# Another order of the seven products of a group, in a transformer block on eight cores

## The chip, the cores and the metric

The kernel runs on the eight cores of one Trainium2 chip. Each core handles 1,024 of the 8,192 tokens and reads all weights; no core waits for another. The metric is the device time of the slowest core, in microseconds (us).

PE is TensorE (matmuls), DVE is VectorE, ACT is ScalarE, POOL is GpSimd and SP is SyncE; POOL and SP only issue DMAs here.

## The reference

```python
x = hidden_states                                  # (4, 2048, 4096), float32
x = x + 0.5 * ffn(layernorm(x))                    # same weights in both ffn
x = x + attn(layernorm(x))
x = x + 0.5 * ffn(layernorm(x))

def ffn(x):                                        # w12 (8192, 4096), w3 (4096, 4096)
    x1, x2 = split(x @ w12.T + b12)
    return (silu(x1) * x2) @ w3.T + b3

def attn(x):                                       # 32 query heads, 8 key/value heads, D = 128
    q, k, v = rope(x @ Wq), rope(x @ Wk), x @ Wv
    # scores between the 32 + 32 (repeated) heads of one token, softmax over heads
    return (softmax(q k.T / sqrt(D)) @ v) @ Wo
```

## The kernel before

Every large product is tiled in **groups**, numbered G = 0 to 135. A group makes two blocks of 128 output rows for all 1,024 tokens, over a contraction of 4,096. Split in halves of rows, contraction and tokens, that is a 2 by 2 by 2 product, and the kernel does it by a scheme of Strassen's kind with 7 half-size products in place of 8. Each of the seven is 16 matmuls of 128x128 by 128x512 (`t_mms`).

The activations stand in SBUF as seven **slabs** of [128, 16, 512] bf16: 0, 1, 4 and 5 (buffers T0 and T1, called **planes** when they are stored to and loaded from DRAM tensor `xp`), and 2, 3 and 6 (buffer Y), which are sums: slab 2 = 4 + 5, slab 3 = 2 + 1, slab 6 = 2 + 0 (`v_sums`). `ORDER` says which slab stands at which of the seven positions (pos) of a group.

The weights of a group are four **blocks** of 1 MB in float32, loaded by SP into a ring `wst` of six slots (`f_sync`): blocks 0 and 1 of a group early (`early(G)`), blocks 2 and 3 one group ahead, when the combination at pos 5 of the group before has been made. ACT casts single blocks (`s_cast`), DVE adds or subtracts two (`v_combo`); each result is one of six slots of `wcb`. Both run `LAG` = 4 products ahead of what they evict. `f_vector` is DVE's program: one step for each product, with the combination for four products later first, and then `v_post`, the work on the result just finished. `turned` puts the result's work first in the last group of a phase.

The seven results go into four PSUM banks of 2 KB: two positions share a bank, the second accumulating on what stands there, so the bank's first content must have been read (copied by ACT, or added by DVE to a running sum in `sbuf`) before the later product starts. pos 4 and pos 6 share such a bank; the add that reads it is DVE's step of pos 4.

The phases, each a run of groups:

- groups 0 to 31 (**AM**), 88 to 119 (**CM**): the hidden products of a feed-forward, w12; kind "M"
- 32 to 47 (**AP**), 120 to 135 (**CP**): its second product, w3; kind "P"
- 48 to 71 (**QQ**): keys, values, queries; kind "Q"; then the attention (`t_attention`, `v_attention`, `s_attention`, 16 blocks of 64 tokens with three more steps in its pipeline)
- 72 to 87 (**OO**): the product with Wo; kind "P"

At each change of phase all slabs are replaced (`v_transition`). Ahead of AP and CP the planes come from DRAM but for their last row (index 15), which the last group makes itself (`v_post`, `v_hidden_end`; semaphore `vs` counts them, `t_after_hidden` waits for them). Ahead of AM, QQ and CM stands a layer norm: matmuls with ones sum the columns, slabs 5 and 4 are centred (`v_center`), and the factor 1/sigma is made late (`v_rsigma`), spread by four small matmuls (`t_spread`) and used in `v_post`. In AP and OO the sums are taken along the way (`t_stats_group`, which waits for `v_planes` on DVE).

SP runs its loads in the order of its program. At the first group of AP and CP it waits for the last plane before it goes on to the next group's weights:

```python
                if index(G) == 0 and PHASE[G] in (AP, CP):
                    sy.wait_ge(pl[4], PL[PHASE[G]])
```

Of the kernel before, what the change touches and what calls it, by code (L numbers as in the profile page):

```python
# [18 lines left out]
LAG = 4  # L19
# [12 lines left out]
ORDER = (1, 0, 5, 4, 2, 3, 6)  # L32
# [12 lines left out]


SCB = [0]
for _g in range(136):

    SCB.append(SCB[-1] + (3 if _g in (0, 32, 48, 72, 88, 120) else 2))  # L50

# [17 lines left out]

def VP(G, n):  # L70

    return VBASE[G] + n
# [61 lines left out]
def build_program():  # L134
# [47 lines left out]
    QUAD = ((0, 1), (1, 0), (1, 1), (0, 0))  # L182
# [3 lines left out]
    with st:  # L186
# [79 lines left out]
        PLANE = {0: 0, 1: 1, 4: 2, 5: 3}  # L266

# [83 lines left out]
        def g_store_hidden(g, ph):  # L351
# [11 lines left out]
            for n, sl in enumerate((1, 0, 5, 4)):  # L363
                g.wait_ge(pd, 7 * Gl + n + 1)
                g.dma_start(out=slab[sl][:, 0:15, :], in_=xp[PLANE[sl], :, 0:15, :]
                            ).then_inc(pl[sl], 16)

        def g_results(g, ph):
# [30 lines left out]
            if ph == OO:  # L399
                g.wait_ge(mav, 16)  # L400
                for n in range(4):
                    g.wait_ge(xrs[n], 16 * 16)
            else:
                g.wait_ge(vs, 32 if ph == AP else 64)
                g.wait_ge(ax, 1 if ph == AP else 2)
                g.wait_ge(pl[4], PL[ph])
# [5 lines left out]
            for G in range(first(ph), last(ph) + 1):  # L412
                ln = has_ln(G)
                if ln and is_last(G):
                    done = 32 * (15 if ph == AP else 30)
                    g.wait_ge(pd, 7 * G + 1)
                    load_plane(1, 0)
                    g.wait_ge(pd, 7 * G + 2)
                    load_plane(0, 0)
                    g.wait_ge(ls[1], done)  # L420
                    load_plane(1, 1)
                    store(G, 0)
                    g.wait_ge(pd, 7 * G + 3)
                    load_plane(5, 0)
                    load_plane(5, 1)
                    g.wait_ge(ls[0], done)
                    load_plane(0, 1)
                    store(G, 1)
                    g.wait_ge(pd, 7 * G + 4)
                    load_plane(4, 0)  # L430
                    load_plane(4, 1)
                    store(G, 2)
                    store(G, 3)
# [18 lines left out]
        def g_qkv(g):  # L452
            for G in range(first(QQ), last(QQ) + 1):
                top, bot = heads(G)
                if is_last(G):

                    def tile(n, pos):
                        g.wait_ge(pd, 7 * G + pos + 1)
                        for lo, hi in ((0, 15), (16, 31), (32, 48)):
                            g.dma_start(out=atile(n)[:, lo:hi, :], in_=qkvD[n, :, lo:hi, :]  # L460
                                        ).then_inc(atl[n], 16)

                    def second(r, h):
                        g.dma_start(out=qkvD[4:, :, h, :].rearrange("n p t -> p n t"),
                                    in_=x4[:, r, 512:].rearrange("p (n t) -> p n t", t=128)
# [4 lines left out]
                    tile(0, 4)  # L470
                    tile(1, 5)
                    g.wait_ge(vp, VP(G, 8))
                    second(0, top)
                    second(1, bot)
                    tile(2, 6)
                    tile(3, 6)
# [13 lines left out]
        def g_attention(g):  # L490
            for i in (0, 1):
                g.wait_ge(qst[i], 16 * 24)
            for n in range(4, 8):
                g.wait_ge(mvt, 2 * (n - 4) + 2)
                g.dma_start(out=atile(n), in_=qkvD[n]).then_inc(atl[n % 4], 16)
# [14 lines left out]
        def f_sync(sy):  # L510
# [9 lines left out]
            def early(G):  # L520

                if G >= 2:
                    sy.wait_ge(cd, 5 * (G - 2) + 5)
# [5 lines left out]
            for G in range(NG):  # L529
                if G == 0:  # L530
                    sy.wait_ge(lx[4], 32)
                if G >= 1:

                    sy.wait_ge(cd, 5 * (G - 1) + 4)
                    sy.wait_ge(ca, 2 * (G - 1) + 1)
# [20 lines left out]
        def t_ready(t, G, pos):  # L556
            ph = PHASE[G]
            if pos < 2:
                t.wait_ge(ca, 2 * G + pos + 1)
# [876 lines left out]
```

## Time and profile before

| | |
|---|---|
| median of 3 runs | 3584.45 us (3580.11 to 4005.34) |
| the profiled execution | 3581.13 us |
| its span on the slowest core | 3579.6 us; the eight cores 3572.0 to 3579.6 us |
| PE busy | 3440.3 us (96%) |
| DVE busy | 2769.5 us (77%) |
| ACT busy | 1090.3 us (30%) |
| bytes moved | 770.26 MB, 215 GB/s over the span |

A busy time is the sum over an engine's instructions without their overlap. A matmul's row gives when it ran in the pipeline, so sixteen of them in a row take 3.45 us, as the starts of the next rows show. The cores agree within 8 us, so one core's timeline stands for all. The profiled execution is 1.5 us longer than its span.

### The profile page before, as it was taken

The page shows a single profiled execution, that of the slowest core. Times are in us where ns is not written, and L with a number is a line of the kernel's source. Part 1 is how long each engine was busy: PE and PEld are TensorE (multiplying, and loading weights), DVE is VectorE, ACT ScalarE, POOL GpSimd, SP SyncE. Part 2 cuts the span into 40 slices and gives each one's busy share as a digit, 9 for nine tenths or more (in the row PEclk, how much of TensorE's full clock was granted, in tenths as well). Part 3 has the DMA queues.
Part 4 walks back from the last instruction along what each step waited for, and adds up shares of the span by engine and source line. Part 5 has one row for each costly group of instructions (what it writes and reads, how often), then busy time and mean ns, then how long its engine had stood idle before and what let it go on. Part 6 is the DMA issues. An engine that isn't in the chain of part 4 may idle for free.

```text
span 3579.6 us, 48061 instructions; the slowest of 8 cores (3572.0 to 3579.6 us)
## 1 busy us (share of the span) xinstructions
PE 3440.3 (96%) x16360; PEld 1545.5 (43%) x16360; DVE 2769.5 (77%) x2592; ACT 1090.3 (30%) x1211; POOL 413.5 (12%) x735
## 2 busy tenths in 40 slices
PE   5999999999999989999997999989999999989999
PEld 1444444443444434444444444434444444434444
DVE  3887787777878787777777878778788778787776
ACT  4222222222444431221225333432222222223332
POOL 1000000000222210000001222210000000011111
PEclk8999999999999999999995999999999999999999
DMA  9566666667888866655655587874554554578775
GB/s 186 158 180 188 190 176 184 197 179 240 275 262 279 272 237 213 208 189 188 206 188 200 204 276 266 285 266 171 197 180 173 200 182 174 194 260 283 268 251 181
DMA packets 138782, 770.26 MB, mean 215 GB/s; under 512 B 20843, under 2 KB 29040, under 8 KB 66352
## 3 DMA queue, kind: packets, MB, share of 16 engines
q1 hardware_dynamic: 78624, 570.51, 48.0%
q0 software_dynamic: 59920, 196.69, 17.9%
q8 instruction: 135, 2.21, 0.2%
q14 instruction: 103, 0.84, 0.1%
HBM read 681.44 MB, written 94.11 MB: 217 GB/s over the span
## 4 chain that ended last, share of the span: by engine, by line
PE 88%; DMA 4%; DVE 4%; issue 3%; ACT 1%; POOL 0%; DVEq 0%; another core or an unknown queue 0%; ACTq 0%; POOLq 0%
PE ps L580 86%; DMA T<-xp 3%; DMA T<-xT 1%; DVE Y L1051 1%; DVE wcb L1032 1%; PE ps L587 1%; ACT T L986 0%; DVE tmp L1067 0%; PE ps_s L738 0%; POOL T L348 0%; PE ps_o L771 0%; ACT Y L828 0%; DVE smb L1321 0%; PE ps L607 0%; DMA outT<-xr 0%
## 5 line engine op out<-in xcount | busy, mean ns | idle before, releaser
L580 PE MATMUL ps<-T,wcb 128*128 128x512 bf16 x8704 | 1930.1, 381 | 26.9 <-DMA T<-xp 18.5
L1032 DVE TENSOR_TENSOR wcb<-wst 128x2048 bf16<-128x2048 f32 x680 | 1544.8, 2285 | 12.5 <-DMA wst<-w_t 11.4
L580 PE MATMUL ps<-Y,wcb 128*128 128x512 bf16 x6528 | 1438.8, 380 | 27.6 <-DVE Y L1051 25.7
L580 PEld LDWEIGHTS ps<-T,wcb 128*128 128x128 bf16 x8704 | 849.2, 98 | 1073.8 <-issue 75.5
L580 PEld LDWEIGHTS ps<-Y,wcb 128*128 128x128 bf16 x6528 | 638.3, 98 | 806.3 <-issue 43.5
L905 ACT ACTIVATE sbuf<-ps 128x512 f32<-128x512 f32 x278 | 165.4, 595 | 1726.3 <-PE ps L580 1632.8
L793 ACT ACTIVATE wcb<-wst 128x2048 bf16<-128x2048 f32 x272 | 517.4, 1903 | 97.5 <-PE ps L580 48.4
L1157 DVE TENSOR_TENSOR sbuf<-sbuf,ps 128x512 f32<-128x512 f32 x130 | 89.4, 688 | 263.7 <-PE ps L580 263.7
L1139 DVE TENSOR_TENSOR sbuf<-sbuf,ps 128x512 f32<-128x512 f32 x136 | 93.4, 687 | 194.6 <-PE ps L580 194.6
L879 ACT ACTIVATE lnw<-xr 128x512 bf16<-128x512 f32 x120 | 75.3, 627 | 348.5 <-DVE xr L1207 188.8
L1161 DVE TENSOR_TENSOR sbuf<-sbuf,ps 128x512 f32<-128x512 f32 x136 | 93.4, 687 | 93.8 <-PE ps L580 93.7
L355 POOL DMA_DIRECT2D xp<-x x30 | 16.2, 541 | 1173.4 <-DVE x L1179 1173.4
L1119 DVE TENSOR_TENSOR sbuf<-sbuf 128x512 f32<-128x512 f32 x136 | 93.6, 688 | 71.6 <-ACT sbuf L905 71.5
L855 ACT ACTIVATE xr<-xr,b3h 128x512 f32<-128x512 f32 x128 | 90.6, 713 | 49.0 <-DMA xr<-x2T 47.2
L1125 DVE TENSOR_TENSOR sbuf<-sbuf,ps 128x512 f32<-128x512 f32 x136 | 92.6, 681 | 7.8 <-ACT rb L815 7.4
L1189 DVE TENSOR_TENSOR sbuf<-sbuf,ps 128x512 f32<-128x512 f32 x136 | 92.6, 681 | 2.1 <-PE ps L580 1.9
L887 ACT ACTIVATE lnw<-lnw 128x512 bf16<-128x512 bf16 x120 | 75.7, 631 | 17.7 <-ACT lnw L879 0.4
L391 POOL DMA_DIRECT2D xp<-lnw x120 | 64.3, 540 | 104.3 <-DVE lnw L1234 99.8
L479 POOL DMA_DIRECT2D qkvD<-x x23 | 20.4, 888 | 477.3 <-DVE x L1182 462.8
L923 ACT ACTIVATE gb<-tmp,b12sb 128x512 bf16<-128x512 f32 x64 | 46.2, 723 | 41.4 <-DVE tmp L1127 41.4
L380 POOL DMA_DIRECT2D outT<-xr x64 | 34.7, 543 | 206.6 <-DVE xr L1210 179.1
L587 PE MATMUL ps<-T,ones 128*32 128x512 bf16 x64 | 23.6, 512 | 33.3 <-DMA T<-xT 33.3
(105 smaller groups left out, 1404.6 us busy)
## 6 DMA issues: line engine op xcount, KB each, us to landing
wst<-w_t SPq DMA_DIRECT2D x384, 1024.0 KB, 10.6
wst<-wq_t SPq DMA_DIRECT2D x64, 1024.0 KB, 7.7
wst<-wo_t SPq DMA_DIRECT2D x64, 1024.0 KB, 11.9
xr<-xT POOLq DMA_DIRECT2D x64, 256.0 KB, 5.0
x1T<-xr POOLq DMA_DIRECT2D x64, 256.0 KB, 6.8
wst<-wk_t SPq DMA_DIRECT2D x16, 1024.0 KB, 9.2
wst<-wv_t SPq DMA_DIRECT2D x16, 1024.0 KB, 7.7
xr<-x1T POOLq DMA_DIRECT2D x64, 256.0 KB, 4.6
```

The costliest lines, as they stand in the source:

```text
L580: mm = t.matmul(bank(G, k), wcb[:, q % RING, c, :], slab[k][:, c, :], start=(c == 0 and pos in (0, 1, 4, 5)), stop=(c == 15), skip_group_c ...
L793: s.activation(wcb[:, q % RING], wblk(G, pos), AF.Copy).then_inc(ca, 1)
L855: s.activation(xr[:, n, :], xr[:, n, :], AF.Identity, bias=b3h[:, c:c + 1]).then_inc(ab, 1)
L887: s.activation(lnw[:, (4, 6, 5, 7)[n], :], lnq(G, n), AF.Square).then_inc(aq, 1)
L905: s.activation(sbuf[:, scol(G, pos), :], bank(G, ORDER[pos]), AF.Copy).then_inc(sc, 1)
L1032: v.tensor_tensor(wcb[:, q % RING], wblk(G, i0), wblk(G, i1), op).then_inc(cd, 1)
L1119: v.tensor_add(s4, s4, s3).then_inc(vp, 1)
L1125: v.tensor_sub(s3, s4, bank(G, 5)).then_inc(vp, 1)
L1139: v.tensor_sub(s4, s4, bank(G, 4)).then_inc(vp, 1)
L1157: v.tensor_add(s4, s4, bank(G, 2)).then_inc(vp, 1)
L1161: v.tensor_add(s4, s4, bank(G, 3)).then_inc(vp, 1)
L1189: v.tensor_add(s3, s3, bank(G, 6)).then_inc(vp, 1)
```

## The change

`ORDER` becomes (0, 5, 4, 1, 2, 3, 6) from (1, 0, 5, 4, 2, 3, 6). With it:

- Casts stand at pos 0 (block 1) and pos 3 (block 0); combinations at pos 1 (blocks 0 and 2), 2 (blocks 3 and 1), 4, 5, 6. Still two casts and five combinations.
- Planes are loaded in the order 0, 5, 4, 1, so the two that slab 2 needs come second and third.
- DVE's step ahead of the result of pos 4 now makes a combination (pos 1 of the next group) first; its step of pos 6 makes none.
- In the first group of a phase the running sum is made inside the transition (`v_add` between halves of `v_sum`), with one copy by ACT fewer.
- PE does the first two products of AP and CP up to row 15 and then finishes both after `vs` has its full count.
- At the start, group 0 does slab 5 and slab 1 among the statistics of the second half (order 5, 1, 0, 4). The spreading of 1/sigma moves behind the first product of the phase's second group.
- Ahead of the attention the second half of the tokens is taken first (`TILES`), so slabs 1 and 5 of OO are complete half way; their products stand in the last steps of the attention. DVE takes 2 of 4 evictions in the last three blocks (`ACTS`).
- SP's wait for the last plane at AP and CP is gone; at QQ and CM it waits for the last part of slab 1, now the last plane.

```diff
-ORDER = (1, 0, 5, 4, 2, 3, 6)
+ORDER = (0, 5, 4, 1, 2, 3, 6)
+CASTS = (0, 3)
+EARLY = (0, 72)
...
-    QUAD = ((0, 1), (1, 0), (1, 1), (0, 0))
+    QUAD = ((1, 0), (0, 1), (1, 1), (0, 0))
...
+        TILES = (4, 5, 6, 7, 0, 1, 2, 3)
+        ACTS = [3] * 13 + [2] * 3
...
                 if index(G) == 0 and PHASE[G] in PM:
-                    sy.wait_ge(pm[4], PM[PHASE[G]])
-                if index(G) == 0 and PHASE[G] in (AP, CP):
-                    sy.wait_ge(pl[4], PL[PHASE[G]])
+                    sy.wait_ge(pm[1], PM[PHASE[G]])
...
         def t_after_hidden(t, G):
...
+            most(0)
+            most(1)
+            t.wait_ge(vs, 32 * p)
+            t_mms(t, G, 0, 15, 16)
+            t.wait_ge(vp, VP(G - 1, 9))
+            t_mms(t, G, 1, 15, 16)
+            most(2)
+            t.wait_ge(ax, p)
+            t_mms(t, G, 2, 15, 16)
+            most(3)
+            t.wait_ge(vs, 32 * p - 1)
+            t_mms(t, G, 3, 15, 16)
...
-                if i == 0 and ph in LNN and pos == 6:
+                if i == 1 and ph in LNN and pos == 0:
                     t.wait_ge(rch, 3 * LNN[ph] + 3)
                     t_spread(t, tmp, 1, 1)
...
+            for p in range(4):
+                blocks(p)
+            t.wait_ge(ast, 1)
             t_spread(t, stf, 1, 0)
+            blocks(4)
+            blocks(5)
+            t_halves(t, 0, 1)
+            blocks(6)
+            t_ready(t, 0, 3)
+            for cg in range(4):
+                t.wait_ge(ts, cg + 1)
+                t_mms(t, 0, 3, 4 * cg, 4 * cg + 4)
+            blocks(7)
+            t.wait_ge(ast, 3)
+            t_spread(t, stf, 0, 0)
...
+        def v_slabs_ln(v, G):
+            ph = PHASE[G]
+            n = LNN[ph]
+            v_sums(v, ph, 2)
+            v_add(v, G, 1)
+            v_add(v, G, 2)
+            if n:
+                v.wait_ge(pm[1], PM[ph])
+            v_sums(v, ph, 3)
+            v_add(v, G, 4)
...
+            v_variance(v, n)
+            if n:
+                v.wait_ge(pm[0], PM[ph])
+            v_sum(v, ph, 6, 0)
+            v_add(v, G, 6)
+            v_sum(v, ph, 6, 1)
+            v_rsigma(v, n)
+            v_combo(v, 7 * G + 8)
+            v_combo(v, 7 * G + 9)
...
         def v_combo(v, q):
             G, pos = divmod(q, 7)
-            i0, i1, op = {2: (0, 2, ALU.add), 3: (3, 1, ALU.add), 4: (0, 1, ALU.add),
+            i0, i1, op = {1: (0, 2, ALU.add), 2: (3, 1, ALU.add), 4: (0, 1, ALU.add),
                           5: (3, 0, ALU.subtract), 6: (2, 1, ALU.subtract)}[pos]
...
         def v_post(v, G, pos):
...
+            if pos in (1, 2, 3, 4) and later:
+                v_add(v, G, {1: 1, 2: 2, 3: 4, 4: 6}[pos])
...
         def f_vector(v):
             v_first(v)
-            for pos in (0, 1):
-                v_post(v, 0, pos)
             ahead = 10
-            for q in range(6, NQ + LAG):
+            for q in range(LAG, NQ + LAG):
                 G, pos = divmod(q - LAG, 7)
-                turned = pos >= 5 and is_last(G)
-                if q % 7 >= 2 and q >= ahead and not turned:
+                due = q < NQ and q % 7 not in CASTS and q >= ahead
+                turned = pos == 5 and is_last(G)
+                if due and not turned:
                     v_combo(v, q)
                 v_post(v, G, pos)
-                if q % 7 >= 2 and turned and pos == 5:
+                if due and turned:
                     v_combo(v, q)
```

## Rows read from the trace of the kernel before

**Rows 1.** The page: PE's busy time, share of the span, instructions.
```profile
PE 3440.3 (96%) x16360; PEld 1545.5 (43%) x16360; DVE 2769.5 (77%) x2592; ACT 1090.3 (30%) x1211; POOL 413.5 (12%) x735
```

**Rows 2.** Busy time by engine in long stretches; last columns clock, DMA share, GB/s.
```profile
109.75:850.30 740.55, 740.55 (x3425) 335.43 (x3426) 598.86 (x558) 195.74 (x189) 33.83 (x63) 1.00 0.63 185
...
2450.00:3165.00 715.00, 715.00 (x3315) 324.14 (x3313) 575.88 (x535) 187.13 (x180) 33.76 (x63) 1.00 0.53 188
```

**Rows 3.** PE's waits over the span: total us, times, longest.
```profile
PE ps L587 <- DMA T<-xT: 33.3, 7, 20.6
...
PE ps L580 <- DVE Y L1051: 25.7, 17, 4.0
...
PE ps L580 <- DMA T<-xp: 18.5, 7, 5.0
...
PE ps L587 <- DVE lnw L1232: 10.7, 4, 5.2
```

**Rows 4.** Timeline of DVE in steady group 31: start us, us, work, [idle <-releaser].
```profile
839.14 4.49 DVE L1032 TENSOR_TENSOR wcb<-wst 128x2048 bf16<-128x2048 f32 x2
...
853.84 0.69 DVE L1157 TENSOR_TENSOR sbuf<-sbuf,ps 128x512 f32<-128x512 f32 x1 [2.10 <-PE ps L580]
```

**Rows 5.** A weight load issued at 2603.6, in the fourth stretch, us to landing.
```profile
DMA to landing us min/median/max: 6.9/6.9/6.9
```

**Rows 6.** Timelines of PE, then DVE, at the first transition.
```profile
135.27 13.98 PE L580 MATMUL ps<-T,wcb 128*128 128x512 bf16 x64
...
82.02 4.50 DVE L1041 TENSOR_TENSOR T<-T,mb 128x4096 bf16<-128x4096 bf16 x2
...
103.35 3.34 DVE L1067 RECIPROCAL tmp<-tmp 64x512 f32<-64x512 f32 x1
```

**Rows 7.** Timelines of PE, then DVE, after the first hidden product.
```profile
871.66 9.74 PE L580 MATMUL ps<-T,wcb 128*128 128x512 bf16 x32 [3.79 <-DMA T<-xp]
...
896.61 3.62 PE L580 MATMUL ps<-T,wcb 128*128 128x512 bf16 x16
...
905.41 0.61 PE L587 MATMUL ps<-lnw,ones 128*32 128x512 bf16 x2 [5.18 <-DVE lnw L1232]
...
870.10 4.49 DVE L1032 TENSOR_TENSOR wcb<-wst 128x2048 bf16<-128x2048 f32 x2 [4.02 <-DMA wst<-w_t]
...
877.04 4.49 DVE L1051 TENSOR_TENSOR Y<-T 128x4096 bf16<-128x4096 bf16 x2 [2.45 <-DMA T<-xp]
```

**Rows 8.** Us to landing of the weight load issued at 844.1.
```profile
DMA to landing us min/median/max: 25.7/25.7/25.7
```

**Rows 9.** Timelines of DVE, then PE, ahead of the query products.
```profile
1299.17 4.50 DVE L1041 TENSOR_TENSOR T<-T,mb 128x4096 bf16<-128x4096 bf16 x2 [3.97 <-DMA T<-xp]
...
1322.94 5.32 PE L580 MATMUL ps<-Y,wcb 128*128 128x512 bf16 x16 [4.03 <-DVE Y L1051]
...
1328.39 1.13 PE L607 MATMUL ps<-tmp,csel 32*128 32x512 f32 x4
...
1355.02 13.98 PE L580 MATMUL ps<-T,wcb 128*128 128x512 bf16 x64
```

**Rows 10.** Timelines of DVE, then PE, after the attention.
```profile
1965.35 8.90 DVE L1294 TENSOR_TENSOR T<-T 128x4096 bf16<-128x4096 bf16 x4 [1.04 <-ACT T L986]
...
1967.79 16.43 PE L580 MATMUL ps<-T,wcb 128*128 128x512 bf16 x64 [4.29 <-DVE T L1294]
```

**Rows 11.** Timelines of DVE, then PE, ahead of the second hidden product.
```profile
2392.94 4.50 DVE L1041 TENSOR_TENSOR T<-T,mb 128x4096 bf16<-128x4096 bf16 x2 [3.55 <-DMA T<-xp]
...
2450.32 13.98 PE L580 MATMUL ps<-T,wcb 128*128 128x512 bf16 x64
```

**Rows 12.** Timelines of PE, then DVE, after the second hidden product.
```profile
3234.25 13.98 PE L580 MATMUL ps<-T,wcb 128*128 128x512 bf16 x64
...
3183.42 4.49 DVE L1032 TENSOR_TENSOR wcb<-wst 128x2048 bf16<-128x2048 f32 x2 [2.30 <-DMA wst<-w_t]
...
3232.36 2.29 DVE L1032 TENSOR_TENSOR wcb<-wst 128x2048 bf16<-128x2048 f32 x1 [3.32 <-DMA wst<-w_t]
```

More of the change, by code:

```diff
@@ L67, in is_last, with done, copied, nsum @@
     return G == last(PHASE[G])
+FIRST = {1: 1, 2: 2, 4: 3, 6: 4, 3: 5, 5: 6}
 def VP(G, n):
-    return VBASE[G] + n
+    return VBASE[G] + (FIRST.get(n, n) if index(G) == 0 else n)
+def done(G, pos):
+    if G in EARLY and pos < 4:
+        return 7 * G + (3, 1, 4, 2)[pos]
+    return 7 * G + pos + 1
+def copied(G, pos):
+    return 2 * G + 1 + (1 - pos if G in EARLY else pos)
+def nsum(G, pos):
+    return 5 * G + {1: 1, 2: 2, 4: 3, 5: 4, 6: 5}[pos]
+def place(q):
+    G, pos = divmod(q, 7)
+    if G in EARLY and pos == 6:
+        return (q + 1) % RING
+    if G - 1 in EARLY and pos == 0:
+        return (q - 1) % RING
+    return q % RING
+def user_before(q):
+    return max(p for p in range(q) if place(p) == place(q))
 def mtile(G):
@@ L579, in t_mms @@
             for c in range(lo, hi):
-                mm = t.matmul(bank(G, k), wcb[:, q % RING, c, :], slab[k][:, c, :],
+                mm = t.matmul(bank(G, k), wcb[:, place(q), c, :], slab[k][:, c, :],
                               start=(c == 0 and pos in (0, 1, 4, 5)), stop=(c == 15),
@@ L628, in t_first, with blocks @@
-            for u in range(8):
-                block(u)
-            t.wait_ge(ast, 2)
-            t_spread(t, stf, 1, 0)
+            def blocks(p):
+                th = 1 - p // 4
+                t.wait_ge(lx[p], 32)
+                for u in (2 * p, 2 * p + 1):
+                    sl = RAW[u // 8 * 2 + u % 2][0]
+                    cg = u % 8 // 2
+                    for c in range(4):
+                        mm = t_stat(t, th, slab[sl][:, 4 * cg + c, :], u % 8 == 0 and c == 0,
+                                    u % 8 == 7 and c == 3)
+                    mm.then_inc(pst0, 1)
+                for u in (2 * p, 2 * p + 1):
+                    t.wait_ge(sq0, u + 1)
+                    for c in range(4):
+                        mm = t_stat(t, 2 + th, sqs(u)[:, 512 * c:512 * c + 512],
+                                    u % 8 == 0 and c == 0, u % 8 == 7 and c == 3)
+                    mm.then_inc(pst0, 1)
@@ L1007, in s_attention @@
                     s.wait_ge(mav, b + 1)
-                    for j in (0, 1, 2):
+                    if b == NB - 1:
+                        s_bank(s, first(OO), 1)
+                    for j in range(ACTS[b]):
                         evict_av(cp, b, j, sav)
@@ L1012, in f_scalar @@
             s_first(s)
-            for q in range(2, NQ + LAG):
-                if q < NQ and q % 7 < 2:
+            for q in range(4, NQ + LAG):
+                if q < NQ and q % 7 in CASTS:
                     s_cast(s, q)
```

508 lines of the change are left out of this document (252 added, 256 removed).

## The prediction

> **What bounds the kernel now.** I first read busy time: PE works 96% of the span [rows 1]. Then the long stretches inside phases: in the two shown PE is busy in every microsecond at the granted clock 1.00, 2.4 GHz [rows 2], and so it is in three more like them, 2,647 us in all. Nothing that moves work of DVE, ACT or SP can shorten those; the change can only make them longer. What is left are the 932 us around the start, the five changes of phase and the attention. PE's waits [rows 3] name four causes: x and planes arriving, the slab sums on DVE, and the layer norm's planes. They come to 88 us, and the longest single one is the first 20.6 us for x, which the change leaves. So the whole stake is some 2% of the time, and each change of phase must be read by itself. The question in each is where DVE's chain of slab sums ends, since PE's last product of the first group needs the last half slab.
>
> Prices, all from rows: a combination is 2.2 us (a pair takes 4.4, each starting before the one before it has quite ended) and a small add 0.6, or 0.7 when it needs its forerunner [rows 4]; a pair of half-slab operations 4.4 [rows 7, 9]; the reciprocal 3.3 [rows 6]; the spreading 1.1 [rows 9]. Sixteen matmuls are 3.45 us and a group 24.2 (112 in a stretch of rows 2: 740.55 us for 3,425 recorded ones).
>
> **Inside the phases.** Same matmuls, five combinations, two casts. What is new is a combination ahead of the add of pos 4, and PE cannot start pos 6 before that add has emptied the bank. In group 31 that add starts 2.10 us after DVE ran dry [rows 4]. Now the combination fills that gap. Counted from the group's start T: the result of pos 3 is evicted by T+15.3, the combination ends at T+17.5, the add at T+18.2, and pos 6 starts at T+20.7. It needs weight block 2 of the next group by T+17.8. SP issues it when the combination for pos 5 is done, about T+6 (the combination formerly made at pos 6 no longer stands ahead; it was done at T+7 in group 31 [rows 4]), and such a load lands in 6.9 us [rows 5], so at T+13. In phases with a layer norm DVE is some 2.5 us later and it still fits. Cost 0; if a load took 5 us more, each group would lose the excess.
>
> **Start (AM).** The change saves one product behind the last x, but puts the product of slab 1 between the last two blocks of statistics. At 47.95 such a product took 5.15 us, on a clock between its levels [rows 6]. I take 4.3 us; behind it wait the last column sums, their copy by ACT, the last square, the spreading and the mean. So the centring of slab 4 starts near 85.5, not at 82.0 [rows 6] (bounds 83.4 and 86.5). From there, DVE: centring 4.4, sums 4.4, two adds 1.4, sums 4.4, add 0.6, variance 1.4, half sum 2.2, add 0.7, half sum 2.2 = 21.7; PE's last half product 1.8, then a group 24.2 with spreading 1.1: group 2 would start 48.8 us after the centring. Two things come on top. (a) DVE has piled-up work behind the half sum: reciprocal and two combinations 7.7, the first group's results 5.6, two combinations 4.4, add 0.6, combination 2.2, three small steps 2.0, two 1.2, the new combination 2.2, add 0.7: 26.6 us; PE is at pos 6 after 1.8 + 3.45 + 1.1 + 5 x 3.45 = 23.6. A stall of 3.0 us that the old place of the combination did not have. (b) PE's halting before this makes it run the last product slowly, as in QQ, 5.32 us in place of 3.45 [rows 9]: 1.5 us. Group 2 at 85.5 + 48.8 + 3.0 + 1.5 = 138.8, against 135.3 [rows 6]: **+3.5** (-1 to +5).
>
> **After the hidden products (AP, CP).** The idea of the new order is that slab 2 is ready sooner: its planes come second and third. Before, its sum waited for the last plane and started at 877.04 [rows 7]. Now the wait moves. The combination made between the results of pos 5 and 6 of the last hidden group was of blocks 0 and 2; now it is of blocks 3 and 1. Block 3, issued at 844.1, landed 25.7 us later [rows 8], and DVE waited for it until 870.10 [rows 7], but then behind the last rows of the slabs. Now the result of pos 6 and the last row stand behind it. With the load issued 1 us earlier: 868.8, combination 871.0, two small steps 872.6, the gate on ACT 873.6, last row and its difference 875.0, combination 877.2. The sums start there, no sooner than before. Then 4.4 + 0.7 + 2.2 + 4.4 + 0.7 + 2.2 + 2.2 + 1.4 + 2.2 = 20.4: half sum at 897.6, PE's next group at 899.4, against 896.61 [rows 7]: 2.8 us late. Behind it PE waits for the statistics' planes until 905.41, 10.7 us after the last sum (877.04 + 17.6); the adds already made and two combinations in place make that 9.9. **+2** in AP (-4 to +4). In CP the same load held DVE until 3183.42 [rows 12], the same count gives 3.2 us, and group 121 then meets the combination ahead of the add while its load is slow: before, DVE waited 3.32 us to 3232.36 for it [rows 12]. I add 1.5: **+4.7** (-3 to +6).
>
> Of the wait that SP drops: it lets 2 MB of weights go 30 us sooner, beside the planes, and those are what the first sums need. Before, block 3 alone took 25.7 us beside them [rows 8], where a lone load takes 6.9 [rows 5]. I let the last plane land at 880 in place of 876.7. The sum for slab 3, its first user on DVE, comes at 884.4, so this costs nothing; and what it brings, casts sooner, nobody waited for. The Trainium skill (DMA: Bandwidth & Descriptors, Queues, rings and completion order) says that each DMA engine takes turns between the queues that have work, a packet at a time; an even share by that rule would bring the last plane to some 882, an estimate, and the sum would stay.
>
> **Ahead of QQ and CM.** The planes are re-ordered so that slabs 5 and 4 are in before slab 1. The centring of slab 4, at 1299.17 and 2392.94 on the wait for its plane [rows 9, 11], is no longer bound by it, but by DVE itself: the turned combination waits here too for block 3, some 2 and 3 us, and all behind it shifts. I get 1297.7 and 2392.6. With one combination more in the chain, 51.0 us to the next-but-one group, 1.5 for the slow product, and a stall of 0.6 (queries: no gate) or 3.0: 1350.8 and 2448.1, against 1355.02 and 2450.32 [rows 9, 11]: **-4.2** (-7 to -1) and **-2.2** (-6 to +1).
>
> **Attention and OO.** One combination stands ahead of it in place of three, 4.4 us sooner for DVE; but the store that the first normalization waits for now follows one more tile on POOL's queue. I keep 1.6. At the end two products (6.9 us) go into PE's gaps, yet DVE, not PE, sets the end: formerly from 1965.35 four differences 8.9 [rows 10], three sums 13.2, combination 2.2 = 24.4; now it starts 2.4 later, for the extra evictions and two differences among them, and needs 24.8. So it ends 2.4 + 0.4 - 1.6 = 1.2 late, and the statistics' wait after it is 0.8 shorter: **0** (-6 to +3). PE did its first 64 matmuls here in 16.43 us, 2.4 over the full-clock time, but beside DVE's chain, so a warmer clock is worth nothing.
>
> **Sum.** +3.5 + 2 - 4.2 + 0 - 2.2 + 4.7 = +3.8. Against the profiled execution's own 3581.1: **3585 us**. That execution is 3 us under the median of three.
>
> **Rivals.**
>
> *The new order pays* (0.30). If block 3 is in before it is asked for, the sums in AP start with the third plane, near 871.5, where PE's wait ended [rows 7]: 5.7 us sooner than I have it, and as much in CP, 11.4 in all. With the start at its lower bound, -1, and OO at -4, this gives 3565. For it: block 3 was issued beside planes whose order now differs, and DVE's order is tight only there. Against: it would need 16 us, from 844.1 to 860.1, and took 25.7 [rows 8].
>
> *The contention comes on top* (0.12). If the last plane lands after 884.4, that is 7.7 us later than it did, the sum for slab 3 waits, and this decides from there on. Two loads of 6.9 us in its way [rows 5] would do it. Each us beyond costs one, in AP and in CP; 4 us beyond give 3593.
>
> *The combination ahead of the add stalls PE in every group* (0.03), on the slower side: in 130 groups, once block 2 lands later than T+17.8. With 0.4 us each: +52, 3637. Against it are 5 us of room.
>
> *It does what it says, but to nobody* (0.10): all changes of phase stay within a microsecond, 3581.
>
> *The clock.* After its 3.79 us of idling in AP PE needed 9.74 us for 32 matmuls [rows 7], 2.7 over. Now it would idle 7 us after the second product. The Trainium skill (TensorE: Matmul & The Clock Gate, The HAM clock gate) has PE at 1.2 GHz once it has idled for long enough, until it has been busy again. Were three products slow, PE rather than DVE would end the group, about 3 us later in AP and in CP each: 3591 (0.05).
>
> **How the numbers follow.** My sum has 0.40. The terms' half-widths, taken as independent, give about 9 us around it; the range goes down to the paying order and up past contention and clock: 3564 to 3597. Outside lie some 0.2. A difference under 2% can't be told apart here by the verdict, 72 us, and only the stall in every group comes near it: faster 0.01, same 0.97, slower 0.02.
>
> **What would show it.** Right: DVE's wait for weights between the results of pos 5 and 6 of groups 31 and 119, ending near 869 and 3182; PE idle some 7 us after its first 30 matmuls of group 32; a wait of PE's pos 6 for the add of pos 4 in groups 1 and 89 of 3 us, and none in the stretches. Wrong: PE idle in a stretch; planes later than 884; the sums in AP starting near 871.

## The result and the profile after

The changed kernel takes **3592.5 us** (median of 11 runs, 3588.95 at the fastest) against 3584.45; the ratio is 1.0028, with a 95% interval of 1.0019 to 1.0038, so it is 10 us slower. I had forecast 3585, within 3564 to 3597. The profiled execution took 3590.75 us, 1.7 more than its span. Some executions of every kernel here take several per cent longer, with a lower granted clock on one half of the chip or both; all ratios and comparisons leave them out. The page gives PE more busy time than [rows 1], for the same matmuls; some of them now run at a lower clock.

```profile
PE 3449.7 (96%) x16360; PEld 1546.3 (43%) x16360; DVE 2779.3 (77%) x2595; ACT 1086.4 (30%) x1203; POOL 413.7 (12%) x735
```

The span of each core (us, then the mean granted clock) holds the first surprise. Before, the cores lay within 8 us. Now one core of each pair (0 and 1, 2 and 3, and so on) is 18 to 20 us longer than the other:

```profile
core 4: 3571.0 us, clock 0.982
core 5: 3589.1 us, clock 0.979
core 6: 3582.8 us, clock 0.979
core 7: 3564.4 us, clock 0.980
```

PE's waits over the span of core 5, the longest, answer to [rows 3]. Behind them stand DVE's waits for the weights of w12 and w3, before (core 3) and after (core 5); each has total us, times, longest:

```profile
PE ps L612 <- DVE sbuf L1228: 41.9, 14, 4.8
...
PE ps L619 <- DVE lnw L1342: 19.4, 15, 3.0
...
PE ps L612 <- DMA T<-xp: 1.3, 1, 1.3
```

```profile
DVE wcb L1032 <- DMA wst<-w_t: 11.4, 6, 4.0
...
DVE wcb L1116 <- DMA wst<-w_t: 61.1, 37, 7.2
```

The wait for planes has gone from 18.5 to 1.3 us, which is what the change was after. In its place PE waits 41.9 us for line 1228, the add that empties the bank of pos 4, and the slab sums, 25.7 us before, are down to 4.5. DVE's own waits for weights have gone from 11.4 us in 6 to 61.1 in 37.

To see where the time goes I lay the cores' timelines side by side. The marks are the starts of DVE's add of pos 4 in a group; each row is the us from one group's to another's.

| from, to | before, core 3 | after, core 5 | after, core 7 |
|---|---|---|---|
| start, 2 | 152.8 | 155.5 | 151.9 |
| 2, 30 (AM) | 676.9 | 676.5 | 676.5 |
| 30, 31 | 24.2 | **31.5** | 27.6 |
| 31, 33 | 69.2 | 63.2 | 63.1 |
| 33, 47 (AP) | 350.5 | **362.9** | 351.5 |
| 47, 50 | 99.0 | 92.5 | 91.9 |
| 50, 71 (QQ) | 507.6 | 507.6 | 507.6 |
| 71, 74 | 161.6 | 161.3 | 159.7 |
| 74, 86 (OO) | 300.4 | 300.0 | 303.1 |
| 86, 87 | 25.0 | **30.8** | 26.3 |
| 87, 90 | 100.6 | 94.5 | 93.7 |
| 90, 118 (CM) | 676.9 | 676.5 | 676.5 |
| 118, 119 | 24.2 | **30.1** | 29.1 |
| 119, 122 | 82.9 | 78.4 | 78.4 |
| 122, 135 (CP) | 314.3 | 314.3 | 314.1 |

Every change of phase became shorter, by 4.5 to 6.5 us in four of five. The last group ahead of three of them (31, 87, 119) became longer by about as much. AP lost 12 us on core 5; from the start of group 34 to that of 47 the four longer cores lost 3.5 to 12.1 us and the four others at most 1.5. Both losses have the same source: DVE waits for weight block 2. First group 31; DVE's timeline on core 5 (start, us, work, idle before it):

```profile
853.29 0.68 DVE L1264 TENSOR_TENSOR tmp<-ps,rb 128x512 f32<-128x512 f32 x1
861.22 2.29 DVE L1116 TENSOR_TENSOR wcb<-wst 128x2048 bf16<-128x2048 f32 x1 [7.25 <-DMA wst<-w_t]
863.43 0.68 DVE L1228 TENSOR_TENSOR sbuf<-sbuf,ps 128x512 f32<-128x512 f32 x1
...
870.17 2.29 DVE L1116 TENSOR_TENSOR wcb<-wst 128x2048 bf16<-128x2048 f32 x1 [3.09 <-DMA wst<-w_t]
...
878.23 4.49 DVE L1138 TENSOR_TENSOR Y<-T 128x4096 bf16<-128x4096 bf16 x2
```

The new combination ahead of the add waits 7.25 us for block 2. The add is done at 864.1, and PE, with the result of pos 5 long behind it, waits too (its timeline answers to [rows 7]):

```profile
852.35 7.07 PE L612 MATMUL ps<-Y,wcb 128*128 128x512 bf16 x32
864.26 6.16 PE L612 MATMUL ps<-Y,wcb 128*128 128x512 bf16 x16 [4.84 <-DVE sbuf L1228]
870.26 7.07 PE L612 MATMUL ps<-T,wcb 128*128 128x512 bf16 x32
878.11 3.61 PE L612 MATMUL ps<-T,wcb 128*128 128x512 bf16 x16 [0.79 <-ACT sbuf L970]
883.00 3.61 PE L612 MATMUL ps<-T,wcb 128*128 128x512 bf16 x16 [1.27 <-DMA T<-xp]
...
901.71 3.62 PE L612 MATMUL ps<-T,wcb 128*128 128x512 bf16 x16
908.23 0.39 PE L619 MATMUL ps<-lnw,ones 128*32 128x512 bf16 x2 [2.90 <-DVE lnw L1342]
```

The last product then takes 6.16 us where a product takes 3.45, at a granted clock of 0.58 (864.3 to 870.4): a stall of 4.84 costs 7.5 in all. Block 2 was issued at 844.9; the second pair of lines is the same block in the middle of AM:

```profile
L553 SPq DMA_DIRECT2D wst<-w_t x1: 327/327/327, 844.9 to 844.9; - x1
...
DMA to landing us min/median/max: 16.2/16.2/16.2
...
L553 SPq DMA_DIRECT2D wst<-w_t x1: 328/328/328, 506.5 to 506.5; - x1
...
DMA to landing us min/median/max: 6.8/6.8/6.8
```

At 506.5 it lands in 6.8 us. At 844.9 POOL's plane loads have begun, and it takes 16.2. The Trainium skill (DMA: Bandwidth & Descriptors, Queues, rings and completion order) has each DMA engine take turns, packet by packet, between the queues with work. The 2.4-fold time beside the planes agrees with a share of that kind and doesn't prove it.

In AP there are no planes to load, but PE's time in a stretch of 325 us is short by 10.5 on core 5 (first line) and by 0.9 on core 7 (second; columns as in [rows 2]):

```profile
935.00:1260.00 325.00, 314.45 (x1453) 137.64 (x1454) 252.59 (x268) 151.65 (x202) 82.17 (x153) 1.00 0.78 263
...
935.00:1260.00 325.00, 324.12 (x1503) 142.22 (x1501) 258.55 (x274) 156.66 (x208) 84.34 (x157) 1.00 0.81 273
```

The same load, issued in group 34 on core 5 and in group 35 on core 7, shows the difference:

```profile
L553 SPq DMA_DIRECT2D wst<-w_t x1: 327/327/327, 944.0 to 944.0; - x1
...
DMA to landing us min/median/max: 10.1/10.1/10.1
...
L553 SPq DMA_DIRECT2D wst<-w_t x1: 328/328/328, 958.5 to 958.5; - x1
...
DMA to landing us min/median/max: 6.3/6.3/6.3
```

Core 5's DVE waits for it. This puts everything behind it on DVE late, so that PE waits for the add 1.66 us and for the layer norm's planes up to 1.67 and 1.11 in such a group. The two also differ in when they ask: core 7 does 9.0 us after the start of its group 35, and core 5 was already late in group 34 and asked 13.1 us after its start.

```profile
954.20 2.29 DVE L1116 TENSOR_TENSOR wcb<-wst 128x2048 bf16<-128x2048 f32 x1 [4.07 <-DMA wst<-w_t]
```

### The profile page after: what moved, and what is told of

Same layout as the page of the kernel before. It is cut to its first block, busy times and chain, and to the rows that moved or that the text cites. A ratio compares the mean times of both kernels' runs of the same rounds, so it can differ in the third digit from the quotient of the medians.

```text
span 3589.1 us, 48176 instructions; the slowest of 8 cores (3564.4 to 3589.1 us)
## 1 busy us (share of the span) xinstructions
PE 3449.7 (96%) x16360; PEld 1546.3 (43%) x16360; DVE 2779.3 (77%) x2595; ACT 1086.4 (30%) x1203; POOL 413.7 (12%) x735
## 4 chain that ended last, share of the span: by engine, by line
PE 81%; DVE 7%; DMA 7%; issue 4%; ACT 1%; POOL 0%; DVEq 0%; SPq 0%; ACTq 0%; POOLq 0%
PE ps L612 79%; DMA wst<-w_t 4%; DVE wcb L1116 2%; DVE Y L1138 1%; DMA T<-xT 1%; DMA T<-xp 1%; PE ps L619 1%; DMA wst<-wk_t 0%; DVE T L1125 0%; DVE lnw L1342 0%; DVE sbuf L1302 0%; DVE lnw L1340 0%; ACT T L1071 0%; DVE xr L1320 0%; DMA qkvD<-x 0%
## 5 line engine op out<-in xcount | busy, mean ns | idle before, releaser
L1116 DVE TENSOR_TENSOR wcb<-wst 128x2048 bf16<-128x2048 f32 x680 | 1544.7, 2285 | 71.7 <-DMA wst<-w_t 61.1
L612 PE MATMUL ps<-Y,wcb 128*128 128x512 bf16 x6528 | 1454.1, 383 | 46.6 <-DVE sbuf L1228 41.9
L970 ACT ACTIVATE sbuf<-ps 128x512 f32<-128x512 f32 x272 | 161.6, 595 | 1198.9 <-PE ps L612 1192.8
L391 POOL DMA_DIRECT2D xp<-x x30 | 16.2, 541 | 1172.3 <-DVE x L1292 1172.3
L1274 DVE TENSOR_TENSOR sbuf<-sbuf,ps 128x512 f32<-128x512 f32 x136 | 93.4, 687 | 60.3 <-PE ps L612 59.6
L1228 DVE TENSOR_TENSOR sbuf<-sbuf,ps 128x512 f32<-128x512 f32 x136 | 93.4, 687 | 3.8 <-PE ps L612 2.2
L958 ACT ACTIVATE lnw<-lnw 128x512 bf16<-128x512 bf16 x120 | 75.6, 630 | 17.4
L1340 DVE TENSOR_TENSOR lnw<-lnw 128x512 bf16<-128x512 bf16 x64 | 27.0, 422 | 53.4 <-ACT lnw L958 53.4
```

The costliest lines, as they stand in the source:

```text
L612: mm = t.matmul(bank(G, k), wcb[:, place(q), c, :], slab[k][:, c, :], start=(c == 0 and pos in (0, 1, 4, 5)), stop=(c == 15), skip_group_c ...
L958: s.activation(lnw[:, (6, 4, 5, 7)[n], :], lnq(G, n), AF.Square).then_inc(aq, 1)
L970: s.activation(sbuf[:, scol(G, pos), :], bank(G, ORDER[pos]), AF.Copy).then_inc(sc, 1)
L1116: v.tensor_tensor(wcb[:, place(q)], wblk(G, i0), wblk(G, i1), op).then_inc(cd, 1)
L1228: v.tensor_add(s4, s4, bank(G, 2)).then_inc(vp, 1)
L1274: v.tensor_add(s4, s4, bank(G, 3)).then_inc(vp, 1)
```

## The experiments

Each ratio is against runs of the kernel before on the same chip. In 8 the kernel's lines lie 3 below those of the change, in 10 2 above those of the kernel before.

**1. The add first, everywhere.** `turned`, which puts the result's work first, is widened.

```diff
-                turned = pos == 5 and is_last(G)
+                turned = pos == 4 or (pos == 5 and is_last(G))
```

> The changed kernel with one thing different: in every group DVE adds the result of pos 4 first and makes the combination for pos 1 of the next group behind it. Theory A (the combination ahead of the add, waiting for weight block 2, costs PE time): the waits of PE's pos 6 for that add go at groups 1, 31, 49, 87, 89 and 119 and in AP, some 21 us of the 41.9 on the slowest core; the time falls by 12 to 22 us from 3592.5, to about 3575, and the two cores of a pair come within 12 us of each other where they were 20 apart. Theory B (what PE gains at the last group of a phase it loses again at the slab sums, which stand behind the same DVE waits; only groups 1, 49, 89 count): 3592.5 - 7.5 = 3585. Theory C (the loss is contention of the loads with the planes and not the order on DVE): within 3 us of 3592.5.

Measured: **1.0050** (1.0035 to 1.0064), slower than the change itself. All three theories missed. The waits for the add did go at groups 1, 31, 49, 87, 89 and 119, but from group 33 to 47 it needs 365.7 us on its longest core (before: 350.5) and from 74 to 86 305.5. The reason is on DVE (core 0, group 41):

```profile
1132.28 0.69 DVE L1228 TENSOR_TENSOR sbuf<-sbuf,ps 128x512 f32<-128x512 f32 x1 [2.17 <-PE ps L612]
...
1140.49 0.42 DVE L1340 TENSOR_TENSOR lnw<-lnw 128x512 bf16<-128x512 bf16 x1 [1.66 <-ACT lnw L958]
...
1145.56 0.42 DVE L1340 TENSOR_TENSOR lnw<-lnw 128x512 bf16<-128x512 bf16 x1
```

```profile
1121.24 0.39 PE L619 MATMUL ps<-lnw,ones 128*32 128x512 bf16 x2 [1.00 <-DVE lnw L1342]
```

DVE has room for its work in AP and OO only if it fills its idle time. The 2.17 us ahead of the add were full in the change; the work behind it, 1.66 us of waiting for ACT included, now ends 2.2 us later, and PE waits for the layer norm's planes in each group (36 waits, 36.6 us over the span). The kernel before left the same gap ahead of the add (2.10 us in [rows 4]), but it made a combination in the wait for ACT ahead of the planes, and there this kernel, like the change, has nothing. The group becomes 25.4 us where PE needs 25.03. So the combination ahead of the add isn't simply misplaced: in AP and OO it is needed there.

**2. The add first only in the last and second groups of each phase** (`edge = index(G) == 1 or is_last(G)`; `turned = (pos == 4 and edge) or ...`).

> As the run before, but the add stands first only in the last group and the second group of each phase; inside the phases the combination stays ahead. Theory A1 (the 12 us that groups 34 to 46 of AP lost on the slow core of a pair come from this same order): 6 to 12 us above the run before, with PE's waits for the add still in groups 34 to 46. Theory A2 (they come from the layer norm's planes being late on DVE): within 2 us of the run before, and its groups 34 to 46 lose as much.

Measured: **1.0014** (1.0004 to 1.0024), 13 us under the run before and 5 under the change. Both theories took it that the first run would help AP; it harmed it. What this run shows is the edges alone: groups 31, 87 and 119 take 24.2, 24.9 and 24.2 us (by the marks of the table), but the stretches behind them 67.8, 98.5 and 85.9, which is 4 to 7.5 more than after the change. PE's gain in group 31 mostly returns as idling in group 32. AP from 33 to 47 still takes 360.1 us on the longest core.

**3. SP's wait put back in the changed kernel** (`sy.wait_ge(pl[1], PL[PHASE[G]])` at the first group of AP and CP).

> The changed kernel with SP's wait for the last plane at the first group of AP and CP put back. Theory A (the dropped wait neither gains nor costs): within 2 us of 3592.5, the start of group 33 within 1 us. Theory D (2 MB of weights beside the planes delay block 3 of group 32 and the planes, and with them the slab sums in both phases): 5 to 10 us faster, 3585. Theory E (the dropped wait is what lets casts and loads run ahead): 3 to 8 us slower, 3598, with waits of PE for the weight copies at group 33.

Measured: **1.0028** (1.0017 to 1.0040), the change's own ratio. Theory A holds here: contention from these 2 MB isn't what makes the change slow.

**4. The gap filled.** As 1, and in AP and OO the combination for pos 4 of the next group is made ahead of the first half of the layer norm's planes.

> As the first run of this call, and in AP and OO the combination for pos 4 of the next group stands ahead of the first half of the layer norm's planes, where DVE idled 1.66 us for ACT in every group, in place of between the two halves. If the order on DVE makes PE wait for the planes (15 waits, 19.4 us on the slowest core, of which some 8 us in AP): 3 to 8 us under the first run. If these waits only follow from late weights, which the first run mends: within 2 us of it. If the first half's planes then come too late for PE: slower by 0.6 us a group, 18 us.

Measured: **1.0059** (1.0040 to 1.0078), so none of the gain came; the interval overlaps that of 1, and the groups are still 25.4 us. The combination now covers the wait for ACT ahead of the first half of the planes. The second half, whose wait it had covered until then, stands 1.66 us idle in its place (on core 6 from 1144.8 to 1146.4).

**5. Combinations drawn ahead.** From here on the change's order on DVE stays, but the combinations for pos 4, 5 and 6 are made one product sooner. SP's loads wait for these.

```diff
-                due = q < NQ and q % 7 not in CASTS and q >= ahead
+                step = (1, 1, None, None, 0, 0, 1)[pos]
+                q = q + (step or 0)
+                due = (step is not None and q < NQ and q >= ahead
+                       and not (pos == 6 and is_last(G)))
```

> The changed kernel with DVE's combinations for pos 4, 5 and 6 each made one product sooner, the one for pos 4 so at the end of the group before, while DVE waits for the result of pos 6; the combination ahead of the add of pos 4 stays where it is. SP's loads hang on the combinations for pos 5 and 6, so each is issued some 2 to 3 us sooner against the same deadline. Theory A (the waits of PE's pos 6 in AP and in the last group of a phase come from weight block 2 landing late): the waits in AP go (5.6 and 3 us on the slow cores), those of groups 31, 87 and 119 fall by 2 us or more each; 3592.5 - 12 = 3580. Theory B (the loads are held by bandwidth and not by their issue, so they land when they did): within 3 us of 3592.5. Theory C (DVE is near its limit in AP, as the runs with the add first showed by 0.4 us a group, and a combination ahead of the result of pos 6 makes the layer norm's planes late): 3592.5 + 12 = 3604.

Measured: **1.0007** (0.9996 to 1.0017), 7.5 us under the change: theory A, as far as it goes. Its stretch of AP (the same one, core 0), then DVE's waits for weights and PE's for the add over the span:

```profile
935.00:1260.00 325.00, 325.00 (x1508) 142.63 (x1507) 258.59 (x273) 156.73 (x208) 83.97 (x156) 1.00 0.83 274
```

```profile
DVE wcb L1116 <- DMA wst<-w_t: 27.2, 14, 7.3
```

```profile
PE ps L612 <- DVE sbuf L1228: 38.4, 11, 4.8
```

Two things changed at once in AP. Both halves of the planes now have a combination to cover their wait for ACT, which 4 gave to one alone. And block 2 is asked for sooner, 5.8 us after the group's start where an undisturbed group of the change asks after 9.0; in group 35 it takes 8.9 us to land and is in time. PE misses nothing in the stretch, and groups 47 and 87 are back at 25.03 us. This run can't tell the two apart; 11 bears on it. Not so at groups 31 and 119, where theory A had claimed 2 us each: they stay at 31.5 and 29.5. There the load went out 1.4 us sooner (843.5) and took 17.4 us in place of 16.2, landing at 860.9 instead of 861.1. Beside the planes the earlier issue brought next to nothing, theory B in that place.

**6. As 5, and the add first in second groups** (`turned = ... or (pos == 4 and index(G) == 1)`).

> As the run before, and in the second group of each phase the add of pos 4 stands ahead of the combination. There DVE has piled-up work after the slab sums, and the combination is only one more item ahead of the add: PE waited 3.8 us in group 1 and 2.9 in group 89. If those waits are that, they go and the time is 5 to 7 us under the run before; if the queue on DVE sets the end anyway (as between groups 31 and 33, where 5 of 7 us came back), 0 to 2 us.

Measured: **0.9986** (0.9974 to 0.9998), 7.5 us under 5 and 5 under the kernel before. PE waits 30.1 us for the add in 11 groups on the longest core. The interval ends just below 1; run 9 confirms it.

**7. As 6, and the add first in groups 31 and 119.**

> As the run before, and the add also first in the last groups of AM and CM (31 and 119). With the add first everywhere group 31 was 7.3 us shorter and the stretch to group 33 5.4 longer than in the changed kernel. Theory A (what PE gains there it keeps): 4 to 8 us under the run before. Theory B (DVE's chain of last rows and slab sums sets the end, and PE only idles later): within 2 us of it.

Only one of its runs can be compared, so there is no ratio; it took 3573.6 us, against 3572.4 for the fastest of 6. In the profile, on cores 0 to 3 (granted clock 0.98), the marks 30 to 33 lie 90.6 to 94.1 us apart, and 90.4 to 92.3 on the same cores of 6: nothing was gained. That speaks for theory B, that DVE's chain of last rows and slab sums sets the end, as 2 did.

**8. Block 2 asked for two loads later.**

```diff
+                swapped = index(G) >= 2
+                if swapped and G + 1 < NG:
+                    early(G + 1)
                 load(G, 2)
                 load(G, 3)
...
-                if G + 1 < NG:
+                if not swapped and G + 1 < NG:
                     early(G + 1)
```

> The changed kernel with SP's loads in another order: from the third group of each phase on, blocks 2 and 3 of the next group are asked for behind blocks 0 and 1 of the one after it, so block 2 comes two loads later. It prices the exposure that the prediction put at 5 us of room. Theory A (block 2 is asked for about 9 us after the group's start, lands 10 to 17 us later behind two others, and the combination ahead of the add needs it at 15.3): PE waits 5 us or so for the add in each of some 115 groups, 500 us more. Theory B (loads are done in parallel rather than in turn, and block 2 lands nearly as before): under 30 us more.

Measured: 4418 us in the faster of two runs, **+840 us**. Theory A, and more than it. Block 2 is now asked for 11.8 us after the group's start, where the change does after 6.4. In the middle of AM (PE, then DVE, core 4):

```profile
534.07 7.07 PE L615 MATMUL ps<-Y,wcb 128*128 128x512 bf16 x32
545.00 6.29 PE L615 MATMUL ps<-Y,wcb 128*128 128x512 bf16 x15 [3.87 <-DVE sbuf L1231]
```

```profile
541.97 2.29 DVE L1119 TENSOR_TENSOR wcb<-wst 128x2048 bf16<-128x2048 f32 x1 [6.27 <-DMA wst<-w_t]
```

DVE waits 6.27 us, PE 3.87, and the product behind the stall takes 6.29 us. A group is 30.9 us, 6.7 more than 24.2, so the stall itself is little more than half of its cost. In all PE waits 603.7 us for the add, in 133 groups; most of the rest goes with slow products, with a granted clock of 0.91 on average where it was 0.98.

**9. As 6, with the variance's two operations behind the last half slab sum** at AM, QQ and CM, and one combination ahead of the reciprocal.

> The run with the combinations drawn ahead and the add first in second groups, which was 0.9986 of before, with the two small operations of the layer norm's variance moved behind the last half slab sum at AM, QQ and CM, and one combination made ahead of the reciprocal. Theory A (DVE's chain sets the end there, so 1.4 us off it are 1.4 us off each of three changes of phase): 4 us less, ratio 0.9975. Theory B (what the gate needs then comes later and PE waits for the spreading): within 1 us of that run, with a wait of PE on DVE at the spreading.

Measured: **0.9981** (0.9971 to 0.9992), not to be told from 6. Theory B: PE waits 1.61 us for the add of the first group where it waited 3.12 and then for the reciprocal at the spreading, 1.62.

```profile
100.79 1.89 PE L612 MATMUL ps<-Y,wcb 128*128 128x512 bf16 x8 [1.61 <-DVE sbuf L1228]
...
109.85 1.13 PE L638 MATMUL ps<-tmp,csel 32*128 32x512 f32 x4 [1.62 <-DVE tmp L1154]
```

It is the fastest version of the study, 3572.9 us median of 12, 7 us under the kernel before beside it by its ratio, and 18 under the change.

**10. The kernel before without SP's wait** for the last plane.

> The kernel before with one part of the change alone: SP's wait for the last plane at the first group of AP and CP is dropped. Restoring that wait in the changed kernel left the ratio at 1.0028, so theory A: within 2 us of before, as the 2 MB of weights are not wanted there. Theory B (in the old order the last plane is what the first sum waits for, and weights beside it delay it): 4 to 12 us slower, the sums of AP starting at 880 or later where they started at 877.

Measured: **1.0025** (1.0014 to 1.0036). Theory B by its size, 9 us; the sums of AP start at 879.2, just short of the 880 that it claimed. At CP PE waits for the planes (this kernel, then the kernel before, core 3 of each):

```profile
3185.66 3.61 PE L578 MATMUL ps<-T,wcb 128*128 128x512 bf16 x16 [2.29 <-DMA T<-xp]
3194.43 5.30 PE L578 MATMUL ps<-T,wcb 128*128 128x512 bf16 x16 [5.16 <-DMA T<-xp]
```

```profile
3185.23 3.61 PE L580 MATMUL ps<-T,wcb 128*128 128x512 bf16 x16 [2.65 <-DMA T<-xp]
3189.79 3.61 PE L580 MATMUL ps<-T,wcb 128*128 128x512 bf16 x16 [0.94 <-DMA T<-xp]
```

The plane of pos 3 comes 4.6 us later, and groups 119 to 122 take 87.1 us against 82.9. In AP it is 2 us. The same edit is free in the changed kernel (3), where the last plane has slack on DVE.

**11. The kernel before with the combination one product sooner**, ahead of the add of pos 4, and nothing else.

```diff
-                if q % 7 >= 2 and q >= ahead and not turned:
+                if pos == 4 and q + 1 < NQ and q + 1 >= ahead:
+                    v_combo(v, q + 1)
+                if q % 7 >= 3 and q >= ahead and not turned:
                     v_combo(v, q)
                 v_post(v, G, pos)
-                if q % 7 >= 2 and turned and pos == 5:
-                    v_combo(v, q)
```

> The kernel before, in its old order of products, with the combination for pos 2 of the next group (blocks 0 and 2) made one product sooner, ahead of the add of pos 4, in every group, as the change has it. Theory A (that place is what costs the changed kernel its microseconds at the last groups of phases and in AP, whatever the order of the products): PE's pos 6 waits for the add 3 to 5 us at groups 31, 87 and 119 and 1 to 2 us in some groups of AP, the two cores of a pair draw apart, and the slower one needs 8 to 15 us more than before: 3590 to 3595. Theory B (it takes the new order, with its planes and its fifth chain, to make block 2 late): within 3 us of before.

Measured: **1.0051** (1.0034 to 1.0069), 3593.5 us at the fastest, 18 us slower than before; theory A, a little above its range. Core 5, the longest, PE's waits and its timeline in group 31:

```profile
PE ps L580 <- DVE sbuf L1157: 26.3, 10, 4.6
```

```profile
850.93 7.07 PE L580 MATMUL ps<-Y,wcb 128*128 128x512 bf16 x32
862.43 5.19 PE L580 MATMUL ps<-Y,wcb 128*128 128x512 bf16 x16 [4.43 <-DVE sbuf L1157]
867.46 13.98 PE L580 MATMUL ps<-T,wcb 128*128 128x512 bf16 x64
```

Block 2 was issued at 844.5 and took 14.8 us. Groups 31, 87 and 119 take 31.1, 29.0 and 31.3 us, and the cores of a pair lie 12.3 to 15.5 us apart. AP's stretch from 34 to 46 loses nothing (300.0), other than claimed. The load isn't asked for sooner there: 9.4 us after the group's start, against 9.0 in an undisturbed group of the change, and it lands in 6.6 to 8.2 on this core. What differs is that the old order has a combination ahead of the result of pos 6, in DVE's wait for ACT ahead of the planes. These waits over the span, in the change, in run 5 and here:

```profile
DVE lnw L1340 <- ACT lnw L958: 53.4, 32, 2.0
...
DVE lnw L1340 <- ACT lnw L958: 3.3, 2, 1.7
...
DVE lnw L1230 <- ACT lnw L887: 3.2, 2, 1.6
```

The two kernels that fill this wait lose nothing in AP, and of them only run 5 asks sooner. That speaks for the filled wait, which leaves DVE room to catch up after a late load, as what AP needs; no run fills it without moving the loads in the new order, so it isn't shown by itself.

**12. The change again**, beside 9 to 11.

> The changed kernel as it is, beside the same runs of before as the other three. All theories: 1.0028 again, within 0.001, with one core of each pair some 15 to 20 us longer than the other and DVE's waits for weights at 50 to 60 us on the longest.

Measured: **1.0030** (1.0017 to 1.0043), pairs 16.5 to 18.6 us apart (3568.6 and 3585.6, 3572.7 and 3589.2), DVE's waits for w12 and w3 at 54.7 us. This time cores 1, 3, 4 and 6 were the longer ones.

## Why the prediction was right, and where it was wrong

The time, 3590.8 profiled against 3585, is inside the range, and the sum of +3.8 came out as +9.5 on core 5. In part this is luck. The changes of phase and the start together came out at -2.6, 6.4 less than forecast, and hid half of 12.1 us inside AP that the sum put at nothing. One of my own signs of being wrong, PE idle in a stretch, showed there. The upper part of the range was meant for contention after 884 and a slow clock in group 32, and neither is what filled it. Point by point, between starts of PE's groups, core 5 against core 3 of before:

- **Start**: group 2 at 137.51 in place of 135.27, +2.2 (forecast +3.5). The centring began at 81.5 and not at 85.5; the product of slab 1 took 3.6 us where I had 4.3. That is 4 us off the sum. Against it, the stall in group 1 was 3.83 (3.0), and the first group's last product waited 3.12 us for its add, which I had not counted; that this product would be slow I had, at 1.5 us (5.15 where such a row takes 3.61 at full clock).

```profile
101.73 5.15 PE L612 MATMUL ps<-Y,wcb 128*128 128x512 bf16 x16 [3.12 <-DVE sbuf L1228]
...
132.59 5.08 PE L612 MATMUL ps<-Y,wcb 128*128 128x512 bf16 x16 [3.83 <-DVE sbuf L1228]
137.51 2.75 PE L612 MATMUL ps<-T,wcb 128*128 128x512 bf16 x12
```

- **AP's change**: from group 2 to 34 it is -1.0 (forecast +2). DVE's chain is where I had it: weight wait until 870.17 (869), sums from 878.23 (877.2), half sum ended 898.5 (897.6). But the **7 us of PE idling after 30 matmuls of group 32**, which I named as a sign, did not come on core 5. PE had lost its time already in group 31 and began group 32 at 870.26 (860.47 before). On the kernels that keep group 31 whole it does come: 7.16 us in run 1. The last plane let PE go at 883.00; I had 880, and an even share 882. The sum for slab 3, from 885.44, did not wait, so contention there cost nothing, as forecast.
- **QQ**: -3.9 (-4.2). **Attention and OO's change**: -0.75 (0). **CM**: -0.6 (-2.2). **CP**: +1.4 (+4.7). All in their bounds.
- **Inside the phases**: forecast 0, measured 0 in AM, QQ, CM, CP and, within 3 us, OO, and **+12.1 in AP**. This is the step that failed: "In phases with a layer norm DVE is some 2.5 us later and it still fits." When the load is asked for I had about right: after 6.4 us in AM, and after 9.0 in an undisturbed group of AP (core 7). What I had wrong is the landing, and that a late one would cost no more than itself. Core 5 came out of the change of phase with DVE behind. In group 34 it asked 13.1 us after the group's start and block 2 took 10.1; in group 35 it still asked after 11.3 (972.0, start at 960.7), and the load took 7.7. T+17.8 is missed in both. The landing of 6.9 was from one row of CM, [rows 5], a stretch that moves 188 GB/s [rows 2] where AP moves 263. The kernel before's own trace had the other price: in its group 34, core 3, block 2 was asked for after 9.4 us and took 8.6, past T+17.8 already. I had also not seen that the old combination ahead of the result of pos 6 filled DVE's wait for ACT. Run 5 fills it again and asks 3 us sooner, and the 12 us are gone; run 11 fills it, asks no sooner and loses nothing there.
- **The last group of a phase**: missed altogether. [Rows 8] stood in my own sum: block 3 takes 25.7 us beside the planes. I used it for the combination between pos 5 and 6 and not for block 2, issued just ahead of it and needed 3.5 us sooner. In the kernel before block 2 itself, issued at 843.8, took 15.7 us, and so landed 23.2 us after the group's start. It cost 4.84, 3.35 and 3.45 us of stall in groups 31, 87 and 119. Runs 11 and 2 show that the place of the combination makes the stall, in either order of products. Little of it is left in the total, because the change of phase behind it is shorter by about as much: from mark 30 to 33 core 5 takes 94.7 us where core 3 before took 93.4, from 86 to 90 125.4 (125.7), from 118 to 122 108.5 (107.1).
- **"If a load took 5 us more each group would lose the excess"**: too cheap. Run 8 shows 3.9 us of stall and 2.8 of slow product.
- The **rivals**: "the new order pays" has its number on core 7, 3564.4, but not its mechanism: block 3 wasn't there before it was asked for, DVE waited 4.23 us for it (until 863.81). And the longest core sets the time. "The combination ahead of the add" had 0.03 for every group. It came in another form: in AP on half of the cores, and at three last and two second groups.

By parts: the combination's place alone costs 18 us in the old order (run 11), the change as a whole 10, so the rest of it gives back some 8; the two are not independent, and that difference of ratios is no measurement of its own.

## What to carry to other kernels

When an operation that waits for a load is moved ahead of one that doesn't, the price is set by the slowest landing at that place, so read the landing beside the busiest other queue and in every phase, not one in a calm stretch. Look also at what the moved operation used to cover: one idle gap on a second engine filled or left empty was worth 0.4 us a group here (run 1), and filling it again together with a sooner load (run 5) recovered what moving the wait (run 1) made worse. And a stall on PE often costs more than its length.

## What the runs showed of the hardware

The two cores of a pair are not alike, and weren't before the change. In every profile with late loads one core of each pair is longer: by 12.3 to 15.5 us in run 11 and 16.5 to 20.2 in the change; before, it was 5.4 to 6.3. Which one differs from run to run (cores 0, 2, 5, 6, then 1, 3, 4, 6). The longer core's loads land later. In groups 34 to 46 of the kernel before block 2 took 8.0 to 8.4 us at the median on cores 1, 3, 5 and 7, and 5.9 to 6.3 on their partners; no one waited for it. In group 34 of the change it took 8.4 to 10.1 us on cores 0, 2, 5 and 6, and 6.0 to 6.4 on theirs. In both profiles the core with the later landings had reached group 31 no sooner than its partner, and mostly 0.5 to 6 us later. That the pair shares something through which loads pass, and that the core behind meets the worse landings, would fit; no run separates the two, and the cause stays open. What the change did was to put PE's next product behind loads whose lateness had cost nothing.

After waits of 3.06 to 4.84 us on core 5 of the change, 16 matmuls took 5.1 to 6.4 us instead of 3.6. The length of the wait alone doesn't say it: after 1.66 us (957.24) and after 2.94 us (2454.9) they took 3.61, but 5.30 after one of 1.47 us (2398.6) that came behind two others.
